# A graph layer's gathers of edge rows: ten spare buffers, fourteen steps of gathers issued at the beginning, then 0.8 steps of gathers for each step of scatters

**Profiler page.** The page is one execution under the profiler, slowest core; times in us unless marked ns, Lnnn a source line. Parts: engine busy times, 40 slices in busy tenths (PEclk is TensorE's granted clock), DMA queues, the critical chain, the costliest instruction groups (busy, mean ns, idle before and its releaser), DMA issues. The chain is left out here.

```text
span 728.2 us, 15012 instructions
## 1 busy us (share of the span) xinstructions
PE 560.3 (77%) x3832; PEld 530.3 (73%) x3832; DVE 557.7 (77%) x2373; ACT 524.7 (72%) x1330; POOL 514.6 (71%) x404
## 2 busy tenths in 40 slices
PE   1067588888879888899797987978888878888970
PEld 0057587887768788888786976968878777887870
DVE  6677687877877888878878778797787877887750
ACT  1146677778878788777887887877878967878740
POOL 3602247877887788888878778787787877778785
PEclk9999787988989897987989789897898988989995
DMA  8446768978978979889789798797897987976642
GB/s 194 102 105 149 178 138 176 210 149 180 208 146 194 194 162 208 169 176 210 149 198 199 147 205 180 164 226 143 182 208 146 213 166 156 200 136 123 106 51 16
DMA packets 278378, 119.42 MB, mean 164 GB/s; under 512 B 261583, under 2 KB 268824, under 8 KB 278296
## 3 DMA queue, kind: packets, MB, share of 16 engines
q1 hardware_dynamic: 228798, 83.81, 48.0%
q0 software_dynamic: 34576, 18.40, 20.4%
q10 hardware_dynamic: 14922, 16.25, 9.2%
HBM read 71.36 MB, written 48.20 MB: 164 GB/s over the span
## 5 line engine op out<-in xcount | busy, mean ns | idle before, releaser
L414 POOL DMA_INDIRECT out<-final,scatter_idx x196 | 318.0, 1622 | 100.3 <-issue 55.0
L988 PE MATMUL pick_ps<-onehot,node_out 128*96 x1568 | 182.5, 279 | 125.0 <-issue 49.5
L988 PEld LDWEIGHTS pick_ps<-onehot,node_out 128*96 128x96 f32 x1568 | 169.6, 191 | 148.9 <-issue 148.9
L400 POOL DMA_INDIRECT edge_x<-in_x,src_idx x196 | 194.2, 991 | 96.5 <-issue 58.5
L481 ACT ACTIVATE node_out<-node_x,shift,rstd 128x96 f32<-128x96 f32 x637 | 261.2, 458 | 1.1 <-DVE shift L773 1.1
L720 DVE BATCH_NORM_STATS2 stats<-node_x 128x6 f32<-128x96 f32 x784 | 142.5, 244 | 0.9 <-issue 0.9
L791 DVE TENSOR_TENSOR node_out<-node_out,node_x 128x384 f32<-128x384 f32 x196 | 107.1, 547 | 45.2 <-PE pick_ps L988 24.8
L499 ACT ACTIVATE dst_t<-pick_ps 96x336 f32 x98 | 43.6, 445 | 135.2 <-PE pick_ps L988 57.9
L1053 PE MATMUL z_ps<-w_src,src_t 97*128 97x192 f32 x392 | 107.8, 359 | 0.0
L1054 PE MATMUL z_ps<-w_dst,dst_t 96*128 96x192 f32 x392 | 103.0, 346 | 0.0
L1055 PE MATMUL z_ps<-w_attr,attr_t 128*128 128x192 f32 x392 | 101.0, 340 | 0.0
(11 more groups left out here) (117 smaller groups left out, 624.6 us busy)
## 6 DMA issues: line engine op xcount, KB each, us to landing
node_x<-in_x SPq DMA_DIRECT2D x48, 768.0 KB
out<-node_out SPq DMA_DIRECT2D x48, 768.0 KB
dst_across<-dst_pad ACTq DMA_DIRECT2D x49, 256.0 KB
attr<-in_edge_attr SPq DMA_DIRECT2D x48, 128.0 KB
edge_x<-in_x,src_idx POOLq DMA_INDIRECT x196
out<-final,scatter_idx POOLq DMA_INDIRECT x196
low_across<-low_pad ACTq DMA_DIRECT2D x44, 64.0 KB
node_x<-in_x SPq DMA_DIRECT2D x1, 624.0 KB
```

The lines of the kernel that those rows point to most:

```text
L400: nc.gpsimd.indirect_dma_start(out=edge_x[i % NS][:, t, :], out_offset=None, in_=x, in_offset=bass.IndirectOffsetOnAxis(ap=src_idx[:, i * ...
L414: nc.gpsimd.indirect_dma_start(out=out, in_=final[j % FINALS][:, t, :], in_offset=None, out_offset=bass.IndirectOffsetOnAxis(ap=scatter_id ...
L988: last = nc.tensor.matmul(pick_ps[0:D, bass.ds(to[b], WINDOW)], node_out[d % NS][:, h * BLOCKS + b, :], onehot[:, bass.ds(of[b], WINDOW)], ...
```

**Starting point.**

| what | value |
|---|---|
| time, median of 3 runs | 730.86 us (728.75 to 732.03) |
| time of the profiled execution, and its span | 730.0 us, 728.2 us |
| TensorE busy (matmuls) | 560.3 us, 77% |
| VectorE busy | 557.7 us, 77% |
| ScalarE busy | 524.7 us, 72% |
| GpSimd busy | 514.6 us, 71% |
| DMA traffic | 119.42 MB, mean 164 GB/s |
| packets of the queue of the indirect DMAs | 34,576, 20.4% of 16 engines' span |
| mean granted TensorE clock | 0.875 |

**Reference program.**

```python
h = jnp.maximum(_layernorm(x, axis=-1), 0.0)
concat = jnp.concatenate([h[src], h[dst], edge_attr], axis=-1)
gates = jax.nn.sigmoid(concat @ W_e + b_e)
messages = jax.nn.softplus(concat @ W_n + b_n)
gated = gates * messages
h_new = jax.ops.segment_sum(gated, dst, num_segments=n)
edge_count = jnp.clip(segment_sum(ones, dst, num_segments=n), 1.0, None)[:, None]
return x + h + h_new / edge_count
```

**Modification.**

`dst_t` is filled from the left as the steps go by, so its right end is unused until late. Ten spare buffers of one step's edge rows are laid over its last columns; each may be used up to a step that `spare_until` gives. A table made when the program is built gives each step a buffer, the free one that was used longest ago. GpSimd issues the gathers of 14 steps before its first scatter. After that `gathers_before(j)` says how many steps are to be gathered before the scatters of step j: 14 + 35 j / 42, rounded up. Each buffer has a semaphore of its own. The work itself and the number of DMAs stay the same.

```diff
@@ -24,7 +24,6 @@
 NS = 4
 NM = 3
 FINALS = 4
-LAG = 5
 BY_DVE = 3
 NEAR = 32
 PAD = float(1 << 20)
@@ -47,6 +46,9 @@
 CELLS = 2 * BLOCKS + 1
 LINE = 4 * BLOCKS
 LOWS = 3
+SPARES = 10
+EARLY = NS + SPARES
+SPARE_COL = 20688
 LOOK = 4 * P
 assert STEPS * TB == TILES and STEPS * CHUNK >= NODES > (STEPS - 1) * CHUNK and LOOK - P > REACH
 
@@ -92,7 +94,10 @@
         src_idx = sb("src_idx", [P, TILES], I32)
         scatter_idx = sb("scatter_idx", [P, TILES], I32)
 
+        edge_x = [sb(f"edge_x{u}", [P, TB, D]) for u in range(NS)]
         dst_t = sb("dst_t", [P, TILES * P + REACH])
+        edge_x += [dst_t[:, SPARE_COL + v * TB * D:SPARE_COL + (v + 1) * TB * D].rearrange("p (t d) -> p t d", t=TB)
+                   for v in range(SPARES)]
         place_row = dst_t[D:D + 1, 0:HALVES * LINE].bitcast(I32)
         room_at = [TILES * P // 2]
 
@@ -115,9 +120,9 @@
         look_i = room(LOOK, I32)
         fine = room((BLOCKS + 1) * LOOK).rearrange("p (q e) -> p q e", q=BLOCKS + 1)
 
+        assert room_at[0] <= SPARE_COL
         node_x = [sb(f"node_x{u}", [P, R, D]) for u in range(NS)]
         node_out = [sb(f"node_out{u}", [P, R, D]) for u in range(NS)]
-        edge_x = [sb(f"edge_x{u}", [P, TB, D]) for u in range(NS)]
         attr = [sb(f"attr{u}", [P, TB, DE]) for u in range(NS)]
         src_h = [sb(f"src_h{v}", [P, TB, D]) for v in range(2)]
         dst_across = [sb(f"dst_across{v}", [P, TB, P], I32) for v in range(2)]
@@ -202,7 +207,7 @@
         attr_loaded = sems("attr_loaded")
         across_loaded = sems("across_loaded", 2)
         low_loaded = sems("low_loaded", LOWS)
-        gathered = sems("gathered")
+        gathered = sems("gathered", NS + SPARES)
         node_stored = sems("node_stored")
         scattered = sems("scattered", FINALS)
         stats_done = sem("stats_done")
@@ -273,6 +278,29 @@
 
         block = ctx.enter_context(nc.Block())
 
+        def spare_until(v):
+
+            first_half = (SPARE_COL + v * TB * D - BEYOND - REACH) * 2 // GROUP + 1
+            return first_half // 2 - 2
+
+        edge_buffer, edge_reuse, edge_count, user = [], [], [], [-1] * (NS + SPARES)
+        for i in range(STEPS):
+            free = [b for b in range(NS + SPARES) if b < NS or i <= spare_until(b - NS)]
+            b = min(free, key=lambda b: (user[b], b))
+            edge_count.append(1 + edge_buffer.count(b))
+            edge_buffer.append(b)
+            edge_reuse.append(user[b])
+            user[b] = i
+
+        def edge_rows(i):
+            return edge_x[edge_buffer[i]]
+
+        def gathers_before(j):
+
+            return min(STEPS, EARLY + -(-j * (STEPS - EARLY) // (STEPS - LEAD - 4)))
+
+        assert all(gathers_before(j) >= min(STEPS, j + 5) for j in range(STEPS))
+
         def runs_step(i):
             return 0 <= i < STEPS
 
@@ -383,41 +411,48 @@
             nc.gpsimd.affine_select(out=ident[:, :], in_=ident[:, :], compare_op=ALU.not_equal, fill=1.0, base=0,
                                     pattern=[[-1, P]], channel_multiplier=1).then_inc(const_done, 1)
 
-            def step(i):
+            def look():
+                pool.wait_ge(first_tile_done, 1)
+                pool.wait_ge(dst_stored, 16)
+                pool.sem_inc(pool_go, 1)
+                nc.gpsimd.indirect_dma_start(out=look_i, out_offset=None, in_=dst_pad,
+                                             in_offset=bass.IndirectOffsetOnAxis(ap=first_tile_i[:, :], axis=0)
+                                             ).then_inc(look_loaded, 16)
+
+            def gather(i):
                 if i == 0:
-                    pool.wait_ge(first_tile_done, 1)
-                    pool.wait_ge(dst_stored, 16)
-                    pool.sem_inc(pool_go, 1)
-                    nc.gpsimd.indirect_dma_start(out=look_i, out_offset=None, in_=dst_pad,
-                                                 in_offset=bass.IndirectOffsetOnAxis(ap=first_tile_i[:, :], axis=0)
-                                                 ).then_inc(look_loaded, 16)
-                if runs_step(i):
-                    if i == 0:
-                        pool.wait_ge(src_idx_done, 1)
-                    wait(pool, edge_norm_done, i - NS + 1)
-                    pool.sem_inc(pool_go, 1)
-                    for t in range(TB):
-                        nc.gpsimd.indirect_dma_start(
-                            out=edge_x[i % NS][:, t, :], out_offset=None, in_=x,
-                            in_offset=bass.IndirectOffsetOnAxis(ap=src_idx[:, i * TB + t:i * TB + t + 1], axis=0),
-                        ).then_inc(gathered[i % NS], 16)
-                j = i - LAG
-                if runs_step(j):
-                    wait(pool, final_done, j + 1)
-                    if j == 0:
-                        pool.wait_ge(scatter_idx_done, 1)
-                    for c in ((0, 1) if j == 0 else (j + 1,)):
-                        if runs_step(c):
-                            pool.wait_ge(node_stored[c % NS], chunk_dmas(c))
-                    pool.sem_inc(pool_go, 1)
-                    for t in range(TB):
-                        nc.gpsimd.indirect_dma_start(
-                            out=out, in_=final[j % FINALS][:, t, :], in_offset=None,
-                            out_offset=bass.IndirectOffsetOnAxis(ap=scatter_idx[:, j * TB + t:j * TB + t + 1], axis=0),
-                            bounds_check=NODES - 1, oob_is_err=False, compute_op=ALU.add).then_inc(scattered[j % FINALS], 16)
-
-            for i in range(STEPS + LAG):
-                step(i)
+                    pool.wait_ge(src_idx_done, 1)
+                wait(pool, edge_norm_done, edge_reuse[i] + 1)
+                pool.sem_inc(pool_go, 1)
+                for t in range(TB):
+                    nc.gpsimd.indirect_dma_start(
+                        out=edge_rows(i)[:, t, :], out_offset=None, in_=x,
+                        in_offset=bass.IndirectOffsetOnAxis(ap=src_idx[:, i * TB + t:i * TB + t + 1], axis=0),
+                    ).then_inc(gathered[edge_buffer[i]], 16)
+
+            def scatter(j):
+                wait(pool, final_done, j + 1)
+                if j == 0:
+                    pool.wait_ge(scatter_idx_done, 1)
+                for c in ((0, 1) if j == 0 else (j + 1,)):
+                    if runs_step(c):
+                        pool.wait_ge(node_stored[c % NS], chunk_dmas(c))
+                pool.sem_inc(pool_go, 1)
+                for t in range(TB):
+                    nc.gpsimd.indirect_dma_start(
+                        out=out, in_=final[j % FINALS][:, t, :], in_offset=None,
+                        out_offset=bass.IndirectOffsetOnAxis(ap=scatter_idx[:, j * TB + t:j * TB + t + 1], axis=0),
+                        bounds_check=NODES - 1, oob_is_err=False, compute_op=ALU.add).then_inc(scattered[j % FINALS], 16)
+
+            look()
+            for i in range(EARLY):
+                gather(i)
+            i = EARLY
+            for j in range(STEPS):
+                while i < gathers_before(j) and edge_reuse[i] <= j + 2:
+                    gather(i)
+                    i += 1
+                scatter(j)
             for u in range(FINALS):
                 pool.wait_ge(scattered[u], 16 * TB * ((STEPS - 1 - u) // FINALS + 1))
 
@@ -508,7 +543,7 @@
                 if runs_step(k):
                     wait(act, trans_done, k - 1)
                     for t in range(TB):
-                        last = nc.scalar.activation(src_h[k % 2][:, t, :], edge_x[u][:, t, :], ACT.Relu,
+                        last = nc.scalar.activation(src_h[k % 2][:, t, :], edge_rows(k)[:, t, :], ACT.Relu,
                                                     bias=shift[u][:, t:t + 1], scale=rstd[u][:, t:t + 1])
                     last.then_inc(edge_norm_done, 1)
                 if k == 0:
@@ -828,12 +863,12 @@
                 if 2 <= i + 3 < GROUPS:
                     one_hot(i + 3)
                 if runs_step(i):
-                    dve.wait_ge(gathered[i % NS], 16 * TB * (i // NS + 1))
+                    dve.wait_ge(gathered[edge_buffer[i]], 16 * TB * edge_count[i])
                 for r in range(TB):
                     if runs_step(d):
                         added = node_sum(d, r * QUARTER, (r + 1) * QUARTER)
                     if runs_step(i):
-                        last = nc.vector.bn_stats(stats[:, r, :], edge_x[i % NS][:, r, :])
+                        last = nc.vector.bn_stats(stats[:, r, :], edge_rows(i)[:, r, :])
                 if runs_step(d):
                     added.then_inc(node_sum_done, 1)
                 if runs_rows(i):
```

**Outcome.** Slower: a run takes 5.2% more time than it did.

The changed kernel takes 767.01 us (median of 10 runs, 763.48 to 773.19) against 729.99 us (median of 10 runs, 725.38 to 733.96): a ratio of 1.0521, 95% interval 1.0481 to 1.0561. It is 37 us slower. The profiled execution has a span of 762.7 us against 728.2 us.

What follows compares the result with a forecast made beforehand. The loop of TensorE, ScalarE and VectorE was taken to bound the kernel at 13.3 us a step. With 0 us in loop and tail and perhaps 0.5 us from fewer gathers in the DMA queues, it forecast 730.3 us, range 723 to 735.

Steps and rivals of the forecast that it cites:

- Forty gathers go into idle time that GpSimd has at the start: At the start: 40 x 1.26 = 50 us of gathers fit GpSimd's waits, ending near 83 us, before the first scatter at 100.49.
- The strongest way to slower: At the start: burst shares DMA engines with first node-row loads, delaying first steps some 6 us, to 737 us; slower 0.17.
- GpSimd does not hold the loop: Steady part: TensorE, ScalarE and VectorE set 13.3 us a step, GpSimd needs 12.9 us and keeps up; 0 us change.
- VectorE's idle time of 0.0 us ahead of the statistics: Steady loop: VectorE never idles before the gathered rows' statistics, taken as evidence against GpSimd holding the loop (up to 40 us).
- The 0.9 us a step: Later steps: GpSimd's cost falls from 12.9 to 12.0 us, and the difference becomes waiting for final rows.
- At the end nothing is taken off: Last five steps: scatters stand back to back, 37 us, with no gathers among them before the change either; 0 us.

**Why the prediction was wrong.**

The prediction said no change (730.3 us, range 723 to 735); the kernel became 5.2% slower, 767.01 us against 729.99 us. The main cause is the unbroken row of 56 gathers at the start. While GpSimd issues gathers back to back, one each 1.26 us, the instructions and the signals of the other engines come through late, and the pipeline stands nearly still: from 28 to 83 us VectorE was busy for 8.7 us where it was busy for 34.7 us before, and the first final rows came at 141.4 us where they came at 99.0 us. With one small memset behind each of the same 56 gathers, which GpSimd waits for, VectorE was busy for 40.3 us in that stretch, the first final rows came at 91.5 us, and the kernel was 0.9% faster than the one before (710.72 us against 716.5 us on another chip; ratio 0.991, 0.9872 to 0.9949) instead of 5.2% slower.

Point by point:

- **Forty gathers go into idle time that GpSimd has at the start, for 0 us.** This is the step that failed. The gathers did go there, and ended at 83.09 us as forecast, well ahead of the first scatters. But GpSimd's idle time was counted as free because GpSimd was free. The price fell on the engines that had work: +42.4 us to the first final rows. The trace of the kernel before had the warning in it. Behind its own sixteen gathers in a row VectorE stood for 4.66 us ahead of an instruction that waits only for VectorE itself, and the gap closed, with what hangs on it 5.7 us sooner, when these gathers were issued four at a time. (The time stayed, 729.84 us: twelve later gathers then stood in one row, with waits of ScalarE and VectorE of up to 8.68 us beside them, and the first final rows came at 99.94 us.)
- **The strongest way to slower: the burst shares the DMA engines with the first loads of node rows, 6 us.** That the burst at the start is where time would be lost was right, the mechanism and the size were not. The DMA engines were busy for 0.20 of the time in the bad stretch. With only a quarter of each row gathered in ten of the fourteen steps (0.14, 19 GB/s instead of 45 GB/s) the kernel took 768.85 us, the same. The Trainium skill, page "DMA: Bandwidth & Descriptors", section "Queues, rings and completion order", says that each DMA engine takes its queues by turns, packet by packet; by that rule gathers in one queue would not starve the loads in another. The trace agrees so far as it goes: there was room in the DMA engines, and what was late was not their data.
- **Nor is it a lock between GpSimd and VectorE alone.** TensorE's picks ended at 67.5 us, and ScalarE and VectorE both went on at 91.4 us. TensorE was busy for 5.6 us and ScalarE for 3.6 us of the 55 us. The Trainium skill, page "SBUF — State Buffer", section "SBUF: two separate sides", tells of a port pair that GpSimd and VectorE lock against each other, and that TensorE and ScalarE never wait for. By that rule alone, ScalarE would have copied the picks at once; here it waited 24 us for their signal. Which path the signals and instructions share with GpSimd's gathers no run here shows.
- **GpSimd does not hold the loop; 0 us in the steady part.** Missed by 11 us in the other direction. From the first to the last final rows the traces give 611.0 us before and 600.0 us after, and two variants bear it out: 611.7 us with the old schedule and a changed start, 600.3 us with the new schedule and a quarter of the bytes. The granted TensorE clock was 0.88 in that stretch both before and after, so it is not the clock. VectorE's idle time of 0.0 us ahead of the statistics was also the wrong row to read: VectorE waits for a step's gathers ahead of the node sum that stands before them. There the page of the kernel before shows 45.2 us of idle time, none of it put down to the gathers, so the conclusion held (no gather came late), but it doesn't show that GpSimd's work costs the others nothing. The 0.9 us a step did become waiting in part, as forecast: GpSimd's waits for final rows from 180 to 700 us grew from 20.2 to 44.2 us. What gave the 11 us is not shown. It can be the 0.9 us a step by which GpSimd is relieved, or that forty gathers fewer stand there in rows of four. With a gather and a scatter by turns the kernel before became 1% slower, but its gathers came later by this edit (VectorE waited 46.0 us for them), so that run decides nothing.
- **At the end nothing is taken off.** Right in the structure: the scatters of the last five steps stand back to back in both kernels, behind a wait for final rows (716.12 us after, 684.47 us before). From the last final rows to the end it took 3.1 us longer after, 21.3 us against 18.2 us, which was not forecast. Nearly all of it lies behind the start of the last scatter, and it comes with the change: from there to the end of the span it took 10.9 to 11.2 us in all five traces with the change in them, and 8.3 to 8.5 us in the three without. Which part of the change it is, the runs do not show.

The sum of the three stretches, +42.4 - 11.0 + 3.1 us, is the 34.5 us between the two profiled executions.

Rate or number? The same 56 gathers in one row, with pauses of one small memset (one gather each 1.45 us, 2.0 us behind each fourth) or of three (2.0 to 2.5 us), did no harm, with first final rows at 91.5 and 90.4 us. Gathers at 1.26 us did harm in rows of eight (waits of ScalarE of 6.0 and 7.2 us where some 3 us are usual; 752.9 us for a kernel with five such rows) and of twelve (5.9 us), and hardly in rows of four (1.1 us at most). The pause is also a wait of GpSimd for its own memset, so whether the added 0.2 us or the wait is what helps was not separated; a pause without a wait wasn't tried.

**What to carry to other kernels.**

Idle time of an engine is not a free place for its work until one has looked at what that work does to the others: look for engines whose instructions wait for nothing that the trace names, or for their own signals, while another engine issues a long row. Here indirect gathers that GpSimd issues back to back hold up the core's other engines. In later rows, of eight and of twelve, signals that were due during the fourth or fifth gather already came late, and a memset of 0.2 us that GpSimd waits for behind each gather removes it. So an early batch of gathers should be spread or paced gather by gather, not step by step: pacing by two steps at a time still cost 3%, and pacing each gather made the same change a gain of 0.9%.

**What the runs showed of the hardware.**

- A long series of indirect gathers, each of 128 rows, at one each 1.26 us delays other engines' instructions and signals. On VectorE, instructions of 0.26 us with nothing to wait for came 0.7, 1.4 or 2.1 us apart; a signal from TensorE to ScalarE and VectorE took 24 us.
- It does not depend on bytes: with 96 in place of 384 bytes for each row in 40 of the 56 gathers the kernel took 768.85 us, against 767.01 us.
- It outlasts the row. After 56 gathers the others went on 8.4 us after the last one ended, after sixteen 2.2 us (34.75 us against 32.5 us).
- It doesn't set in at once. In the first 16 us of the row, from 12 to 28 us, VectorE was busy for 15.0 of 16 us in both kernels, while the direct loads of node rows kept the DMA engines busy for 0.87 to 0.88 of the time; in a later row of eight a signal that was due during its fifth gather came 4.2 us late. What makes the difference stays open.
- Scatters, at one each 1.86 us, stand twenty in a row at the end, and the last steps of the other engines run through beside them, one each 5.8 to 7.2 us.
- The same kernel before took 730.15 us on one chip and 716.5 us on another, 1.9% apart; only ratios with runs on the same chip can be compared.
